# A convolution kernel's Toeplitz band by one SBUF-to-SBUF DMA, with constants, bias and table loads reordered

### What is the reference?

```python
K = _s4_kernel(Lambda, p, q, B, Ct, step, L)              # L = 4096
y = irfft(rfft(ln(x), 2 * L) * rfft(K, 2 * L), 2 * L)[..., :L] + D * ln(x)
x = x + ln(y)
z = ln(x)
x = x + ln(z @ kernel + bias + (z @ A_eff.T) @ B_eff.T + (z @ A_shared.T) @ B_shared.T)
```

### What does the change do?

The row goes to the band in one DMA that reads SBUF, issued ahead of the bias's transfers. `e2s` and `idsf` count on a semaphore of their own, so VectorE waits for these two of the seven constants before `hrot`, and for the others at the 13th squaring. ScalarE runs an Exp and a Sqrt on a constant before their first real uses. On VectorE two memsets move to the start, the bias's subtraction to the 12th squaring and the first layernorm's finish from the 12th to the 14th.

```diff
-    kz_t = nc.dram_tensor("kz_scr", [1, 640], BF16)
...
-            s.dma_start(out=e2s[:, :], in_=cin["e2"]).then_inc(d_cst, 16)
-            s.dma_start(out=idsf[:, :], in_=cin["identf"]).then_inc(d_cst, 16)
+            s.dma_start(out=e2s[:, :], in_=cin["e2"]).then_inc(d_rot, 16)
+            s.dma_start(out=idsf[:, :], in_=cin["identf"]).then_inc(d_rot, 16)
...
+            s.wait_ge(v_kz0, 1)
+            s.wait_ge(a_kz, 1)
+            s.dma_start(out=band[:, :], in_=bass.AP(kz, 0, [[640, 1], [1, P], [1, CH]])).then_inc(d_band, 16)
             s.wait_ge(v_bias, 1)
             for r, src in [(0, bhi), (1, blo)]:
                 s.dma_start(out=bias_scr[r:r + 1, :].rearrange("1 (p c) -> p c", p=P), in_=src[:, :]).then_inc(d_bias, 16)
             s.wait_ge(d_bias, 48)
             s.dma_start(out=bstk[96:98, :], in_=bias_scr).then_inc(d_bias, 16)
-            s.wait_ge(v_kz0, 1)
-            s.wait_ge(a_kz, 1)
-            s.dma_start(out=bass.AP(kz_t, 0, [[640, 1], [1, 640]]), in_=kz[:, :]).then_inc(d_kz, 16)
-            s.wait_ge(d_kz, 16)
-            s.dma_start(out=band[:, :], in_=bass.AP(kz_t, 0, [[1, P], [1, CH]])).then_inc(d_band, 16)
...
-            t.wait_ge(d_cst, 16 * 7)
+            t.wait_ge(d_cst, 16 * 5)
...
+            v.memset(epsc[:, :], EPS).then_inc(v_eps, 1)
+            v.memset(axb[3 * RANK:BK, :], 1.0).then_inc(v_one, 1)
...
-            v.wait_ge(d_cst, 16 * 7)
+            v.wait_ge(d_rot, 32)
             ts(hrot[:, :], e2s[:, :], col(10), OP.mult)
...
-            v.memset(epsc[:, :], EPS).then_inc(v_eps, 1)
             for i in range(N_SQ):
...
                 if i == 11:
+                    v.wait_ge(a_bias, 1)
+                    v.tensor_tensor(out=blo[:, :], in0=b128[:, :], in1=bhi[:, :], op=OP.subtract).then_inc(v_bias, 1)
+                if i == 13:
                     ln1_finish(0)
                 if 12 <= i < 16:
                     k = i - 12
+                    if k == 0:
+                        v.wait_ge(d_cst, 16 * 5)
...
-            v.memset(axb[3 * RANK:BK, :], 1.0).then_inc(v_one, 1)
-            v.wait_ge(a_bias, 1)
-            v.tensor_tensor(out=blo[:, :], in0=b128[:, :], in1=bhi[:, :], op=OP.subtract).then_inc(v_bias, 1)
             first_evacs(0)
...
         def _(s):
+            s.wait_ge(v_eps, 1)
+            s.activation(out=cols[:, 13:14], in_=epsc[:, :], func=AF.Exp)
             s.wait_ge(d_col, 48)
...
             s.activation(out=xo[:, CH:CH + 1], in_=ctcs[:, :], func=AF.Identity, scale=0.5).then_inc(a_ct, 1)
+            s.activation(out=cols[:, 14:15], in_=epsc[:, :], func=AF.Sqrt)
...
-            s.wait_ge(v_eps, 1)
             s.wait_ge(v_l1, 1)
             s.activation(out=sd1[:, 0:1], in_=mv1[:, 1:2], func=AF.Sqrt, bias=epsc[:, :]).then_inc(a_sd1, 1)
```

More of the change, by code:

```diff
@@ L192, in sem @@
             return e(nc.semaphore(name))
-        d_cst, d_col, d_row, d_pb = sem("d_cst"), sem("d_col"), sem("d_row"), sem("d_pb")
-        d_kz, d_band, d_bias = sem("d_kz"), sem("d_band"), sem("d_bias")
+        d_cst, d_rot, d_col, d_row, d_pb = sem("d_cst"), sem("d_rot"), sem("d_col"), sem("d_row"), sem("d_pb")
+        d_band, d_bias = sem("d_band"), sem("d_bias")
         d_la, d_lb, d_lsh = sem("d_la"), sem("d_lb"), sem("d_lsh")
```

### What did one profiled run look like?

How to read it: one execution, slowest core, us unless ns; L and a number is a source line. 1 busy time by engine, 2 the same in 40 slices (tenths; PEclk the granted TensorE clock), 3 DMA queues, 4 the chain that set the end, 5 groups by cost and what they waited for, 6 DMA issues and landing times.

```text
span 792.7 us, 11159 instructions; the slowest of 8 cores (783.9 to 792.7 us)
## 1 busy us (share of the span) xinstructions
PE 634.4 (80%) x3767; PEld 339.8 (43%) x3767; DVE 292.3 (37%) x678; ACT 252.9 (32%) x443; POOL 142.0 (18%) x270
## 2 busy tenths in 40 slices
PE   0770525767888788889999999999999989999920
PEld 0750324635545555534444444444444433444410
DVE  3452468666788786300020020020020113454332
ACT  1040276466677766400020020020020113543332
POOL 1100000800000000067434442323233210000000
PEclk9995667889999999999999999999999998999975
DMA  7999423996336320369999998686699696999998
GB/s 192 182 150 152 116 106 133 174 248 175 136 107 227 121 113 9 134 93 156 162 209 156 127 184 105 77 172 80 85 267 188 99 226 175 308 284 308 290 299 332
DMA packets 60543, 135.91 MB, mean 171 GB/s; under 512 B 11876, under 2 KB 45094, under 8 KB 55334
## 3 DMA queue, kind: packets, MB, share of 16 engines
q0 software_dynamic: 42176, 42.48, 40.6%
q1 hardware_dynamic: 18312, 92.72, 36.4%
HBM read 131.49 MB, written 46.16 MB: 224 GB/s over the span
## 4 chain that ended last, share of the span: by engine, by line
PE 62%; DMA 16%; DVE 10%; issue 6%; ACT 3%; SPq 2%; DVEq 1%; POOL 0%; ACTq 0%; POOLq 0%
PE pffn L582 31%; DMA y<-x1r 8%; PE pff L519 7%; PE pffn L589 4%; PE pffn L608 4%; PE pconv L479 3%; DMA bias_scr<-blo 2%; DMA lbuf<-wk 2%; PE ptr L498 2%; DVE n2fm L744 2%; DVE ya L826 2%; DMA x1r<-x_scr 2%; ACT ya L982 1%; DMA gq<-gateq 1%; PE psq L415 1%
## 5 line engine op out<-in xcount | busy, mean ns | idle before, releaser
L582 PE MATMUL pffn<-lbuf,n2fm 128*128 128x512 bf16 x1120 | 242.5, 379 | 1.2 <-DVE fst L863 1.2
L377 POOL DMA_DIRECT2D lbuf<-wk x224 | 118.8, 582 | 479.6 <-PE pff L519 184.9
L582 PEld LDWEIGHTS pffn<-lbuf,n2fm 128*128 128x128 bf16 x1120 | 109.5, 98 | 133.6 <-issue 1.7
L883 DVE TENSOR_SCALAR_CACHE_REDUCE fst<-pffn 128x512 f32<-128x512 f32 x40 | 27.7, 692 | 258.5 <-PE pffn L593 258.1
L1010 ACT ACTIVATE fjunk<-fst 128x512 bf16<-128x512 f32 x40 | 25.2, 630 | 257.6 <-DVE fst L883 257.6
L608 PE MATMUL pffn<-lbuf,n2fm 128*128 128x512 bf16 x256 | 56.9, 380 | 4.5 <-DMA lbuf<-wk 4.5
L608 PE MATMUL pffn<-w,n2fm 128*128 128x512 bf16 x256 | 58.9, 390 | 0.0
L519 PE MATMUL pff<-lbuf,n2fm 128*128 128x512 bf16 x256 | 56.6, 379 | 1.1 <-DVE fst L863 1.1
L826 DVE SCALAR_TENSOR_TENSOR ya<-xb,ds,pconv 128x512 f32<-128x512 f32 x64 | 47.1, 737 | 19.5 <-PE pconv L479 13.3
L915 DVE TENSOR_TENSOR x1r<-fr,x1r 128x1024 f32<-128x1024 f32 x32 | 37.1, 1220 | 42.6 <-DMA x1r<-x_scr 36.7
L479 PE MATMUL pconv<-tb,n2fm 128*128 128x512 bf16 (+3 forms) x256 | 49.1, 317 | 0.1
(11 more groups left out here) (187 smaller groups left out, 607.5 us busy)
## 6 DMA issues: line engine op xcount, KB each, us to landing
lbuf<-wk POOLq DMA_DIRECT2D x224, 128.0 KB, 9.3
xb<-u SPq DMA_DIRECT2D x8, 2048.0 KB, 10.9
x_scr<-xb SPq DMA_DIRECT2D x8, 2048.0 KB, 7.5
x1r<-x_scr SPq DMA_DIRECT2D x8, 2048.0 KB, 12.1
y<-x1r SPq DMA_DIRECT2D x32, 512.0 KB, 13.4
f_scr<-fst SPq DMA_DIRECT2D x48, 256.0 KB, 7.2
fr<-f_scr SPq DMA_DIRECT2D x8, 1536.0 KB, 18.9
lbuf<-lora_a POOLq DMA_DIRECT2D x4, 1024.0 KB, 22.3
```

Of the source, the lines that this page charges most:

```text
L377: g.dma_start(out=lbuf[:, 512 * f:512 * f + 512], in_=wk[P * f:P * f + P, col0:col0 + 512]).then_inc(d_w[f], 16)
L582: i = t.matmul(out=pffn[t2][:, :], lhsT=fmcol(f, t2), rhs=lbuf[:, 512 * f:512 * f + 512], start=(f == 0), stop=False)
```

### How fast was the old version?

| what | value |
|---|---|
| median of 3 runs | 794.6 us (791.89 to 797.23) |
| profiled execution, its own time | 794.23 us |
| its span (slowest core) | 792.7 us; the cores 783.9 to 792.7 us |
| busy: PE, DVE, ACT, POOL | 634.4, 292.3, 252.9, 142.0 us |
| chain that ended last | PE 62%, DMA 16%, DVE 10%, issue 6%, ACT 3% |
| its shares for lines in question | DMA bias_scr<-blo 2%, DMA gq<-gateq 1%, PE psq L415 1% |

### Did it help?

Faster: a run takes 2.6% less time than it did.

The changed kernel takes 774.74 us (median of 4 runs, 773.17 to 776.37), the kernel before 795.91 us in the same comparison. The ratio is 0.9738, with a 95% interval of 0.9700 to 0.9775: 21 us less (18 to 24 us by the interval). The profiled execution took 776.37 us, with a span of 774.8 us; its cores span 765.5 to 774.8 us.

A forecast was written before the change was run, and what follows sets the result against it. The prediction took TensorE's wait for the band, held up by the bias bounce, as the bound where the change acts. Shorter preparation and a 14 us direct transfer land it 19 us earlier: 794.6 - 19 = 775.6, about 775 us (764 to 787).

The forecast's parts named there:

- the shorter preparation: Chain of small operations ahead of the kernel row: 4.7 us shorter, perhaps 5, with the row ready at about 54 us.
- TensorE idles for the band and that the bounce holds it up: At line 529 TensorE waits 23.8 us; the row, ready at 58.93 us, goes out only behind the 17.07 us bias bounce.
- the direct transfer takes 14 us among the LoRA loads: Row to band in one transfer: 8.5 us plus 5.6 us, about 14 us, landing near 68 us, 19 us earlier.
- the gain needs the new order, the band ahead of the bounce: At SyncE's issue of the row: the band goes out at once instead of behind the 17.07 us bounce.
- the row's way in one transfer counts: Kernel row to band: one transfer replaces the way to DRAM, 1.96 us, and the way back, 5.61 us.
- the loop carries the gain to the end: Loop behind the band: no transfer there has a fixed hour, so nearly the whole 19 us reaches the end.
- The way to the other side: Band waits for LoRA loads until 79 us, lands near 87 us; time about 794 us (chance of within 1%: 0.11).

### Why was the prediction right?

The prediction was 775 us (764 to 787); 774.74 us was measured. That it came so close is partly luck: 19 us were taken off 794.6 us, while the runs took 21 us off 795.91 us, and both terms of the sum, the shorter preparation and the transfer, were a little too cautious. The main cause of the 21 us is that the bias bounce, two short transfers through DRAM and one back, no longer stands between the kernel row and the band. With the whole change in place but the band behind the bounce and the bias's subtraction late again, the kernel took 796.14 us beside a reference of 800.20 us, a ratio of 0.994 (0.9909 to 0.997) where the change has 0.9738: some 16 us are back.

**That TensorE idles for the band and that the bounce holds it up: right.** TensorE's wait of 23.8 us for the band became one of 9.8 us, and the matrix made of the band is copied at 66.9 us instead of 87.9 us, as a mean of eight cores.

**That the preparation gets 4.7 to 5 us shorter: right, a little low.** On the profiled cores the row is ready 5.45 us earlier. VectorE's chain begins 2.3 us earlier (1.28 us of table load, and operands that landed 1.04 us earlier on this pair of cores, but only 0.2 us as a mean of eight), and the wait for constants took off 2.1 us more. One small VectorE operation took 0.22 us instead of 1.02 us, which was not foreseen. All eight cores show it (0.46 to 1.17 us before, 0.22 us after). On the profiled core of the kernel before it ran at 20 us, while GpSimd was issuing the LoRA loads (17.2 to 23.7 us), and in the changed kernel at 15.4 us, before that begins; whether this is the cause was not tried. The second table load, taken out of the squarings' way, gave 0.8 us instead of 1.28 us, and the matmul that makes the row lost as much on this core by running at the lower clock. Over eight cores the mean gain is 6.6 us. The clock accounts for a part of it: in four cores of the kernel before, the granted clock stood at 0.50 (1.2 GHz) from 54 to 62 us, in the last squarings, and the row began at 61.3 us in them and at 58.8 us in the others; in the changed kernel all cores had the full clock from 42 to 50 us, where its squarings end. With the new transfer alone, without the shorter preparation, the kernel took 784.38 us (0.9815, 0.9765 to 0.9865) and the matrix came 7.8 us later; the interval still touches that of the whole change.

**That the direct transfer takes 14 us among the LoRA loads: 11.9 us were measured.** This is the term that was mis-sized, and its split does not hold. The prediction took 8.5 us for waiting among the loads, half of the bounce's 17.07 us because the band has half its rows, and set 5.6 us on top. But the 17.07 us held the bounce's own time too. With the LoRA loads held back, the band took 6.5 us on idle engines, so the loads add 5.4 us. Most of that passes before the first row leaves: as a mean of eight cores it left 4.5 us after the issue among the loads, and 1.2 us after it without them. From then on the two queues take turns: from 58 to 70 us the load queue sent 269 packets and SyncE's queue 255, about one for one. The Trainium skill ("DMA: Bandwidth & Descriptors", Queues, rings and completion order) says that an engine takes turns between its queues packet by packet; these counts agree. The 269 packets filled 97.9% of the 16 engines' 12 us, some 0.7 us each. The band's 128 rows are 8 for each engine, so the turns take about 8 x 0.7 = 5.6 us, by this estimate; the rows were under way for 5.6 us on the profiled core and 6.7 us as a mean of eight, against 5.0 us on idle engines. So the turns add little; the late first row adds most, and the runs don't show what delays it.

**That the gain needs the new order, the band ahead of the bounce: not so.** The prediction counted the moved subtraction as part of a shorter chain and missed what it does to the bounce. With the band put back behind the bounce, but the subtraction early, the kernel took 778.35 us, a ratio of 0.9752 (0.9711 to 0.9792) like the change's own. The bounce then ran from 43.5 to 50.2 us, during a burst of small load packets, and was done before the row. With the rest of the change in place, either remedy is enough: the order, or the bounce's early start. The early start has a condition: with the subtraction alone moved in the kernel before, where that stage runs some 6 us later, the bounce missed the burst and took 21 us, and the gain was 0.5% (ratio 0.9951).

**That the row's way in one transfer counts: right.** With the two hops by way of DRAM in the new place, the kernel took 787.27 us (0.9858) and the matrix came 7.0 us later; the hop to DRAM alone took 5.9 us among the loads, not the 1.96 us that the kernel before showed on idle engines.

The three parts, each undone by itself (bounce 16 us, direct way 10 us, preparation 6 us, by the ratios, each with some 5 us of uncertainty), add to more than 21 us. They overlap: with the bounce on the path, the band travels after the loads, in 6.8 us instead of 11.9 us, and an earlier row only waits longer.

**That the loop carries the gain to the end: right.** 21.0 us at the matrix are 21.3 us at the last stage's first load. In the two profiled executions a little is given back behind that point: the spans of their slowest cores differ by 17.9 us only, and VectorE's waits for the residual's reload grew from 36.7 to 43.1 us. The kernel before and the changed one, 600 to 800 us:

```profile
DVE x1r L915 <- DMA x1r<-x_scr: 36.7, 4, 10.5
```

```profile
DVE x1r L915 <- DMA x1r<-x_scr: 43.1, 5, 10.8
```

They grew in seven of the eight cores (36.5 to 40.9 us as a mean of all), in one execution of each kernel; why was not tried. The measured medians differ by the full 21 us.

**The way to the other side** (the band waits for the loads to drain at 79 us) did not come about: wherever the band was issued in the middle of the loads, it took 11.9 to 12.5 us.

### What carries over to other kernels?

Look for small transfers that stand in program order ahead of a critical one and can go earlier or later: here they took 17 us on the way of the band though they move 16 KB. A transfer's time belongs to the stretch in which it runs. Among the large load packets of this kernel an estimate is 4.5 us until the first row leaves, and then one load packet of 0.76 us (254 of them filled the 16 engines for 12 us) for each packet that an engine has to send: 4.5 + 8 x 0.76 = 10.6 us for the band, where its last row was through at 11.2 us, and 4.5 + 18 x 0.76 = 18.2 us for the bounce's 288 packets, where 17.5 us (the kernel before) and 18.4 us (the band behind the late bounce) were measured. Clearing the road by delaying the big loads can cost more than it saves: with the LoRA loads after the band, the band came 5.2 us earlier, TensorE then waited 24.2 us for the loads, and the kernel took 788.58 us.

### What did the runs show of the hardware?

- The same bounce of the bias through DRAM took 6.7 us when issued at 43.5 us (direct transfer behind it, subtraction early), and 21.0 us when issued at 49.3 us (early subtraction alone). In the first case 282 of its 288 packets left within 3 us, beside 3188 load packets of 0.1 KB on average; in the second, 240 left in 12 us beside 254 load packets of 7.2 KB. No run changed the packets' size alone, so that the size is the reason fits the counts but was not isolated.
- A transfer's first row can leave late when another queue's loads are under way: 4.0 to 5.3 us after the issue in the eight cores of the changed kernel, and 1.1 to 1.2 us with the loads held back. What delays it is open.
- Reading 128 shifted rows out of one partition of SBUF costs about as much among the loads as reading them from DRAM, 11.9 us against 12.3 us, and a little more on nearly idle engines, 6.5 us against 5.6 us. Each of these rows of 1 KB held an engine for 0.43 us when the engines had no loads, and for 0.06 us in turn with load packets; why was not tried.
- TensorE's granted clock can differ between cores at the same place of the program: from 54 to 62 us it was 0.50 (1.2 GHz) in four cores of the kernel before and full in the other four. The matmuls that make the row took 1.86 us in the former and 1.02 us in the latter. What decides it is open.
